# Cross-attention loop: the next pair's first scores moved directly behind this pair's attend

## The edit

TensorE: the scores of the next pair's batch 0 are issued directly behind attend, ahead of value block 3; the scores of this pair's batch 1 then come behind value block 3, ahead of all four key blocks. The first pair's batch-0 scores stand ahead of the loop. VectorE: `finish_heads` is cut in two; its first part (reciprocal and the last key's share) goes ahead of the next pair's first `mask_max`, its second part, which reads attend's result, behind it. ScalarE: both sets of exponentials come ahead of the copies of key blocks 1 and 3 (in the last full pair too). The amount of arithmetic is unchanged.

```diff
@@ -827,17 +827,14 @@
 
             def one_pair(t, par, nxt):
                 exps(t, par, 0)
-                if nxt is not None:
-                    last_key(*nxt)
-                    copy_k(*nxt, 1)
                 exps(t, par, 1)
-                if nxt is not None:
-                    copy_k(*nxt, 3)
+                last_key(*nxt)
+                copy_k(*nxt, 1)
+                copy_k(*nxt, 3)
                 copy_pt(t, par, 0)
                 copy_pt(t, par, 1)
-                if nxt is not None:
-                    copy_v(*nxt, 0)
-                    copy_v(*nxt, 1)
+                copy_v(*nxt, 0)
+                copy_v(*nxt, 1)
                 high_heads(t, par)
 
             with act.Fori(0, TILES - 1) as t:
@@ -846,10 +843,10 @@
             def pair_fourteen():
                 t, nxt = TILES - 1, (TILES - 1, 1)
                 exps(t, 0, 0)
+                exps(t, 0, 1)
                 last_key(*nxt)
                 copy_k(*nxt, 1)
                 high_unit(0, (0,))
-                exps(t, 0, 1)
                 copy_k(*nxt, 3)
                 high_unit(0, (1,))
                 copy_pt(t, 0, 0)
@@ -1017,7 +1014,7 @@
                 dve.wait_ge(q_full[0], 2 * h + j // 2 + 1)
                 dve.tensor_copy(q_t[:, j, h * HALF:(h + 1) * HALF], query_bank[h][0][:]).then_inc(q_done[0], 1)
 
-            def finish_heads(t, par):
+            def last_values(t, par):
 
                 q = 2 * t + par
                 dve.wait_ge(exp_done, 2 * q + 2)
@@ -1028,7 +1025,12 @@
                     last_part[:], probs[:, :, :, MAIN].rearrange("p b g -> p (b g)").unsqueeze(2).to_broadcast([P, 8, HD]),
                     v_last_now[par][:].rearrange("p b (g d) -> p (b g) d", g=4), ALU.mult))
                 chain.wait()
+
+            def finish_heads(t, par):
+
+                q = 2 * t + par
                 dve.wait_ge(pv_full, q + 1)
+                stand_alone(dve, passed_dve)
                 dve.tensor_tensor(heads[:].rearrange("p n d -> p (n d)"), out_bank[par][:, 0:256],
                                   last_part[:].rearrange("p n d -> p (n d)"), ALU.add).then_inc(pv_read[par], 1)
                 dve.wait_ge(pv_read[par], t + 1 + CREDIT)
@@ -1285,20 +1287,18 @@
             dve.wait_ge(vlast_out, 16)
 
             def one_pair(t, par, nxt):
-                mask_max(t, par, 0)
-                if nxt is not None:
-                    copy_k(*nxt, 0)
                 mask_max(t, par, 1)
-                if nxt is not None:
-                    copy_k(*nxt, 2)
+                copy_k(*nxt, 0)
+                copy_k(*nxt, 2)
                 copy_pt(t, par, 0)
-                if nxt is not None:
-                    copy_v(*nxt, 0)
+                copy_v(*nxt, 0)
                 copy_pt(t, par, 1)
-                if nxt is not None:
-                    copy_v(*nxt, 1)
+                copy_v(*nxt, 1)
+                last_values(t, par)
+                mask_max(*nxt, 0)
                 finish_heads(t, par)
 
+            mask_max(0, 0, 0)
             chain.enter(0, 6)
             with dve.Fori(0, TILES - 1) as t:
                 chain.base = chain.before + 6 * t
@@ -1307,7 +1307,6 @@
             chain.leave(TILES - 1)
             one_pair(TILES - 1, 0, (TILES - 1, 1))
             last = TILES - 1
-            mask_max(last, 1, 0)
             mask_max(last, 1, 1)
             add_rows(0, 0, 0)
             add_rows(0, 0, 1)
@@ -1316,6 +1315,7 @@
             add_rows(0, 0, 2)
             normed(0, 0, 0)
             normed(0, 0, 1)
+            last_values(last, 1)
             finish_heads(last, 1)
             add_rows(0, 0, 3)
             add_rows(0, 1, 0)
@@ -1697,10 +1697,8 @@
                 queries(1, j)
 
             def one_pair(t, par, nxt):
-                scores(t, par, 0)
-                keys(*nxt, 0)
                 scores(t, par, 1)
-                for j in range(1, 4):
+                for j in range(4):
                     keys(*nxt, j)
                 values(*nxt, 0)
                 transpose_probs(t, par, 0)
@@ -1708,18 +1706,19 @@
                 values(*nxt, 1)
                 values(*nxt, 2)
                 attend(t, par)
+                scores(*nxt, 0)
                 values(*nxt, 3)
 
+            scores(0, 0, 0)
             with pe.Fori(0, TILES - 1) as t:
                 one_pair(t, 0, (t, 1))
                 one_pair(t, 1, (t + 1, 0))
             one_pair(TILES - 1, 0, (TILES - 1, 1))
             last = TILES - 1
-            scores(last, 1, 0)
-            for bank in range(2):
-                pe.wait_ge(v_done[bank], 4 * TILES)
+            pe.wait_ge(v_done[0], 4 * TILES)
             project(0, 0, 0)
             scores(last, 1, 1)
+            pe.wait_ge(v_done[1], 4 * TILES)
             project(0, 0, 1)
             project(0, 0, 2)
             transpose_probs(last, 1, 0)
```

## The computation

```python
def xattn(x, context, Wq, Wk, Wv, Wo):          # 16 heads of 32
    q, k, v = heads(x @ Wq), heads(context @ Wk), heads(context @ Wv)
    scores = einsum('bhid,bhjd->bhij', q, k) * 32 ** -0.5
    attn = softmax(where(mask, scores, -max), axis=-1)
    return merge(einsum('bhij,bhjd->bhid', attn, v)) @ Wo

x = x + xattn(layernorm(x), ctx, ...)            # x (32, 32, 512), ctx (32, 257, 384)
x = x + attn(layernorm(x), ...)                  # self attention over 32 rows, with bias bo
x = x + ffn_layer(x)                             # causal attention, then silu(x @ up.T) @ down.T, weighted
```

## Where the time went without the edit

| | before |
|---|---|
| time, median of 3 runs | 844.7 us (842.73 to 846.44) |
| the profiled execution: its own time, its span | 846.56 us, 844.8 us |
| TensorE busy (matmul) | 811.8 us, 96% |
| VectorE busy | 419.1 us, 50% |
| ScalarE busy | 319.4 us, 38% |
| GpSimd busy | 363.3 us, 43% |
| chain that ended last | TensorE 86%, VectorE 7% |
| mean granted TensorE clock | 0.988 |

### Its profile

How to read it: one execution, slowest core, us unless ns; L and a number is a source line. 1 busy time by engine, 2 the same in 40 slices (tenths; PEclk the granted TensorE clock), 3 DMA queues, 4 the chain that set the end, 5 groups by cost and what they waited for, 6 DMA issues and landing times.

```text
span 844.8 us, 18445 instructions
## 1 busy us (share of the span) xinstructions
PE 811.8 (96%) x7414; PEld 643.9 (76%) x7414; DVE 419.1 (50%) x920; ACT 319.4 (38%) x676; POOL 363.3 (43%) x268
## 2 busy tenths in 40 slices
PE   5989899999999999999999999999997999999998
PEld 4867677777777777777787778877875778888886
DVE  5533444444444444445847366566586743635151
ACT  4213333333333333344335335264352343426140
POOL 2521744444444444436547334543364573344420
PEclk9999999999999999999999999999997999999999
DMA  8203111111111111122211010300101231243201
GB/s 282 75 4 92 48 48 47 47 47 47 47 47 47 47 47 47 47 81 87 93 49 51 16 35 2 100 26 26 50 2 50 74 117 59 100 149 101 100 1 50
DMA packets 21918, 52.42 MB, mean 62 GB/s; under 512 B 3057, under 2 KB 9329, under 8 KB 21745
## 3 DMA queue, kind: packets, MB, share of 16 engines
q1 hardware_dynamic: 21872, 51.79, 18.8%
HBM read 49.61 MB, written 2.16 MB: 61 GB/s over the span
## 4 chain that ended last, share of the span: by engine, by line
PE 86%; DVE 7%; DMA 2%; POOL 2%; issue 1%; ACT 1%; SPq 1%; POOLq 0%; DVEq 0%; ACTq 0%
PE proj L133 21%; PE proj L135 20%; PE proj L134 20%; PE quad L133 4%; PE quad L135 4%; PE quad L134 4%; PE quad L1489 2%; PE quad L1440 2%; PE quad L1553 2%; PE tr L1472 2%; PE quad L1472 2%; PE quad L1563 1%; DMA mask_raw<-in_mask 1%; PE tr L1517 1%; DMA res<-in_ctx_main 1%
## 5 line engine op out<-in xcount | busy, mean ns | idle before, releaser
L499 POOL TENSOR_TENSOR unit_lo<-raw,unit_hi 128x1024 fp32r<-128x1024 f32 x50 | 123.5, 2479 | 117.9 <-ACT unit_hi L720 117.3
L133 PE MATMUL proj<-unit_hi 128*128 128x512 f32 x384 | 158.1, 412 | 4.7 <-DVE unit_lo L1245 2.4
L135 PE MATMUL proj<-unit_hi,unit_lo 128*128 128x512 f32 x384 | 151.4, 394 | 0.0
L134 PE MATMUL proj<-unit_lo,unit_hi 128*128 128x512 f32 x384 | 151.0, 393 | 0.0
L133 PE MATMUL proj<-xt_s_hi,unit_hi 128*128 128x512 f32 x256 | 101.5, 396 | 2.9 <-DVE pr_t L1213 2.9
L134 PE MATMUL proj<-xt_s_lo,unit_hi 128*128 128x512 f32 x256 | 99.8, 390 | 0.0
L135 PE MATMUL proj<-xt_s_hi,unit_lo 128*128 128x512 f32 x256 | 99.6, 389 | 0.0
L133 PEld LDWEIGHTS proj<-unit_hi 128*128 128x128 f32 x384 | 72.8, 190 | 31.6 <-issue 14.8
L135 PEld LDWEIGHTS proj<-unit_hi,unit_lo 128*128 128x128 f32 x384 | 72.8, 190 | 16.2
L134 PEld LDWEIGHTS proj<-unit_lo,unit_hi 128*128 128x128 f32 x384 | 73.1, 190 | 13.4
L682 ACT ACTIVATE probs<-probs,exp_bias 128x257 f32<-128x257 f32 x128 | 63.5, 500 | 30.8 <-DVE exp_bias L988 30.8
(11 more groups left out here) (186 smaller groups left out, 1516.4 us busy)
## 6 DMA issues: line engine op xcount, KB each, us to landing
raw<-in_units SPq DMA_DIRECT2D x50, 512.0 KB, 3.7
res<-in_ctx_main SPq DMA_DIRECT2D x16, 768.0 KB, 4.4
x_raw<-in_x SPq DMA_DIRECT2D x8, 256.0 KB, 5.0
v_last_now<-vlast_scratch SPq DMA_DIRECT2D x64, 32.0 KB, 1.8
res<-in_x SPq DMA_DIRECT2D x2, 1024.0 KB, 6.1
out<-res SPq DMA_DIRECT2D x8, 256.0 KB, 3.4
mask_raw<-in_mask SPq DMA_DIRECT2D x16, 64.2 KB, 4.0
raw<-in_wq SPq DMA_DIRECT2D x1, 1024.0 KB, 9.7
```

The costliest lines, as they stand in the source:

```text
L133: pe.matmul(out, left[0], right[0], start=first, stop=False)
L134: pe.matmul(out, left[0], right[1], start=False, stop=False)
L135: return pe.matmul(out, left[1], right[0], start=False, stop=last)
L499: pool.tensor_tensor(lo[:, at, :], unit_raw[v], hi[:, at, :].bitcast(F32), ALU.subtract).then_inc(unit_ready, 1)
```

## Expected

The prediction took TensorE, busy 96% of the span, to bound the cross loop. Saved borders of 3.5 us plus 0.7 us at the first pairs gave 4.2 us, hence 840.6 us, range 838.2 to 844.0.

## On the chip

The kernel now needs 0.64% more time.

| | before | after |
|---|---|---|
| time, median of 7 runs each | 843.99 us (841.64 to 846.44) | 848.95 us (847.89 to 852.0) |
| ratio, 95% interval | | 1.0064 [1.0042, 1.0087] |
| the profiled execution: span | 844.8 us | 848.0 us |
| TensorE busy | 811.8 us, 96% | 810.3 us, 96% |
| one pair inside the loop | 21.34 us | 21.47 us |

The account below looks back on a forecast made before the run.

Parts of the forecast that it names:

- TensorE sets the pace in the loop: In the cross loop: TensorE is busy 96% of the span, so only its own time or a new wait counts.
- One pair of borders goes: On TensorE, first scores behind attend: one pair of borders saved, 0.25 us for each of 14 pairs, 3.5 us.
- nothing else is added per pair: TensorE inside the loop: no new wait; second scores come at 2.92 us as before, VectorE's reads over at 2.48 us.
- The second scores wait about 2 us for the masked maximum in the first pair: First pair, TensorE: no products left ahead of the second scores; the 2.4 us wait one pair later absorbs this wait.
- 0.7 us to be gained: One pair after the first: the second scores fill 0.65 us or so of the 2.4 us wait on GpSimd's split.
- VectorE's reads and ScalarE's later copy of key block 1: Inside the loop: reads over after 2.48 us, scores at 2.92 us; key block 3's bank free with half a microsecond to spare.
- a late ScalarE: In every pair, ScalarE's chain 0.7 us too late, giving about 850 us; the strongest way to slower (slower: chance 0.11).

## Looking back

### Why the prediction was wrong

The change moved the first scores of the next pair directly behind attend. The time was forecast at 840.6 us (838.2 to 844.0), 4 us faster; it came out 0.64% slower (ratio 1.0064 [1.0042, 1.0087], 848.95 against 843.99 us).

The main cause is the wait instructions of the moved scores. The scores carry seven waits and a semaphore step, which TensorE's queue works off in five instructions some 0.1 us apart. Behind a value block, as before the change, they ran two microseconds ahead of the scores, under long products, and cost nothing. Behind attend they stand in the open: its 128 short matmuls keep the queue occupied, and the first of the five came 1.0 us behind attend's start. The scores started 1.61 us behind attend's start, where a product had started 1.22 us behind it. With these waits issued ahead of attend, and nothing else changed, the distance fell to 1.22 us, a pair of the loop from 21.47 to 21.11 us, and the kernel took 1.0009 [0.9981, 1.0036] of the time before. So, by the middle values of the two ratios, the waits account for 0.55% of the 0.64%; with both intervals it may be 0.2 to 0.9%. The pairs say it more sharply: 21.47 or 21.48 us in all three kernels with the waits behind attend, 21.11 and 21.10 us in the two with the waits ahead of it. (The Trainium skill, page "Perfetto Trace Analysis", section "Per-instruction lifecycle", has it that a sequencer-only instruction shows its execution alone, and that the sequencer takes up the next only after its update is pushed. The trace agrees: 51 ns shown, 0.1 us from one to the next.)

Point by point:

- TensorE sets the pace in the loop, and only its own time or a new wait counts: right. It was 96% busy before and after.
- One pair of borders goes (what it costs extra where a group of small matmuls begins and ends among the large products), 0.25 us per pair: right in mechanism and size, once the waits are out of the way. The pair then takes 0.23 us less than before (21.34 to 21.11 us).
- That nothing else is added per pair: this step failed. I read the cost of a group from the distances of its matmuls and took its waits for free, since no wait showed in the list. They were free only for where they stood. They cost 0.36 us per pair (21.47 against 21.11 us), and the gain of 0.23 us became a loss of 0.13 us.
- The second scores wait about 2 us for the masked maximum in the first pair, and the 2.4 us wait for GpSimd's split of a context one pair later absorbs that, with 0.7 us to be gained: the wait came as forecast (2.0 us) and the other one went, but the sum was off. After the change the granted clock fell to half behind the 2.0 us of idleness (products 0.43 us apart instead of 0.23), and at attend of the second pair the kernel was 1.15 us behind instead of 0.7 us ahead. That fall was bad luck: in two other kernels with the same code there and the same 2.0 us wait the clock stayed at full speed. But they were 0.54 us behind all the same, for GpSimd's split then ran across VectorE's product ahead of the next masked maximum (2.7 us instead of 0.38), and TensorE waited another 1.0 and 1.3 us for that maximum. So the 0.7 us was not there either way. With the first scores issued earlier the 2.0 us wait shrank to 0.3 us and the time did not (1.0065 [1.0038, 1.0092]): TensorE then waited 1.6 us for GpSimd's split.
- The last pair behind the loop was not thought of at all. TensorE stopped there for 2.7 us (before: 1.3) and then ran at half clock for seven products; this end costs 2.55 us in that profile. A part of it is luck again: with the first scores issued earlier, which leaves the end as it is, the stop was 2.7 us, the clock stayed at full speed, and the end cost 1.08 us. With that one pair in the old order on TensorE the stop was 1.1 us, but a step of VectorE that takes 0.17 us elsewhere took 2.83 us under GpSimd's memset, TensorE waited 1.8 us for VectorE, and the gain was gone.
- VectorE's reads and ScalarE's later copy of key block 1 do not delay TensorE inside the loop: right; the copy ended 0.7 us ahead of its need. The way to slower that I named, a late ScalarE, was the wrong one; that its price of about 850 us came near the measured time is chance.

From the first scores to the last attend the kernel lost 1.15 us at the start, 1.75 us in 13 pairs and 2.55 us at the end, 5.45 us by the two profiles, beside 5.0 to 5.4 us by the timed runs; that they meet so closely is chance, since with the clock the start came out at 0.54 or 1.15 us and the end at 1.08 or 2.55 us for the same code. The 1.75 us is about what is left of 4.7 us of waits when 3.0 us of saved borders are taken off. Freed of the waits, the pairs give back 3.0 us against the kernel before; the two ends (0.54 and 4.04 us in that profile), and not the loop, then keep the time where it was.

### What to carry to other kernels

A block's waits are part of its cost, and here they were free only behind instructions long enough to hide them; when a block is moved behind a run of short matmuls, issue its waits ahead of that run where the semaphores allow it. A saving of a fraction of a microsecond per iteration has to be weighed against what the same move does at the first and the last iteration, where the filling work is missing, and against work of other engines that shifts onto each other there. A wait list without an entry says that a wait costs nothing where it stands, not that it costs nothing elsewhere.

### What the runs showed of the hardware

GpSimd can hold up VectorE for the length of an instruction. With the waits ahead of attend, in the first pair, VectorE and GpSimd showed:

```profile
86.06 2.70 DVE L1024 TENSOR_TENSOR last_part<-probs,v_last_now 128x256 f32<-128x256 f32 x1
```

```profile
84.97 3.51 POOL L473 TENSOR_TENSOR unit_lo<-res,unit_hi 128x1536 fp32r<-128x1536 f32 x1
```

The product of the last key's share takes 0.38 us inside the loop and 2.70 us here, ending 0.3 us behind GpSimd's split (88.48). The Trainium skill, page "SBUF — State Buffer", section "Who interferes with whom", has an exclusive lock on a port pair that the two share, and a VectorE instruction with two inputs in SBUF contending there with a GpSimd instruction that reads SBUF; these rows, one of each kind, agree.

The granted clock did not fall behind every stop. It stayed at full speed behind the 2.4 us wait of the kernel before, and fell to half behind the 2.0 us wait after the change; behind the same 2.0 us wait in two kernels with the same code up to there it stayed at full speed (1.00 over the 7 us around it, against 0.76). The stop of 2.7 us behind the loop was followed by half clock after the change, and by none when the first scores alone were issued earlier; from attend of pair 15 to attend of pair 16 that is 22.42 against 20.95 us. About one and a half microseconds hang on that.

The stop behind the loop on "issue" was 2.7, 3.0 and 2.7 us in the three kernels that have attend and scores together there, and 1.1 to 1.3 us in the three with a value block between them. In all six traces one load of instructions, 16 KB, falls at this point, and TensorE goes on 1.3 to 1.5 us after the load ends. After the change, in the stretch 391.9 to 393.1 us (DMA queue, kind: packets, MB, share), with the stop ending at 394.27:

```profile
q8 instruction: 1, 0.02, 5.2%
```

So the stop looks like a wait for instructions that had not arrived; no run changed that load alone, and what else fixes the stop's length was not tried.
